# Moving the turning of the sparse matrix into the attention stage, and the graph layers' first weights ahead of their sums

**Profiler page.** The page is one execution under the profiler, slowest core; times in us unless marked ns, Lnnn a source line. Parts: engine busy times, 40 slices in busy tenths (PEclk is TensorE's granted clock), DMA queues, the critical chain, the costliest instruction groups (busy, mean ns, idle before and its releaser), DMA issues. The chain is left out here.

```text
span 3428.5 us, 43054 instructions
## 1 busy us (share of the span) xinstructions
PE 2739.4 (80%) x8578; PEld 1501.7 (44%) x8578; DVE 1633.4 (48%) x4912; ACT 1009.6 (29%) x2889; POOL 1300.8 (38%) x1400
## 2 busy tenths in 40 slices
PE   6589999826766775999899989997999966666663
PEld 5444444413333334445544554465555643333331
DVE  8399999957666666000200020005122254555555
ACT  0276666416666664000300030005111150000002
POOL 1477777627777772100000000000000007777773
PEclk9799999958676667999999999998999986767775
DMA  3255555523333331534243424330432213333332
GB/s 127 63 165 163 165 163 167 164 75 99 106 106 106 106 106 52 200 123 129 93 153 129 134 88 151 122 112 1 169 121 98 97 40 105 105 104 105 104 105 82
DMA packets 283831, 394.49 MB, mean 115 GB/s; under 512 B 50874, under 2 KB 198947, under 8 KB 283299
## 3 DMA queue, kind: packets, MB, share of 16 engines
q1 hardware_dynamic: 195684, 252.35, 22.3%
q0 software_dynamic: 58304, 119.09, 13.0%
q10 hardware_dynamic: 29692, 21.33, 2.0%
HBM read 296.59 MB, written 96.02 MB: 115 GB/s over the span
## 5 line engine op out<-in xcount | busy, mean ns | idle before, releaser
L527 POOL DMA_INDIRECT gathered_sums<-node_table,src_of_use x440 | 416.7, 947 | 1239.7 <-PEq L533 1105.9
L1131 PE MATMUL dense<-adj_tiles,acc 128*128 128x512 f32 (+2 forms) x2100 | 792.3, 539 | 7.6 <-DMA adj_tiles<-adjacency 7.6
L1131 PEld LDWEIGHTS dense<-adj_tiles,acc 128*128 128x128 f32 x2100 | 399.9, 191 | 396.6 <-issue 289.5
L539 PE MATMUL total_g<-gathered_sums,select_sums 128*128 128x256 f32 x880 | 372.4, 545 | 187.5 <-DVE select_sums L547 92.4
L1001 PE MATMUL adj<-pick_lo,pick_hi 128*128 128x200 f32 x1632 | 468.4, 370 | 54.0 <-ACT pick_hi L986 10.9
L1695 PE MATMUL total<-gathered,select 128*128 128x260 f32 x880 | 373.2, 549 | 163.5 <-DVE gathered L1710 84.1
L1672 POOL DMA_INDIRECT gathered<-z_table,src_of_use x440 | 418.3, 951 | 191.0 <-issue 88.3
L1030 POOL DMA_INDIRECT big<-src_scores,big x416 | 392.8, 944 | 164.4 <-issue 126.0
L1656 ACT ACTIVATE gathered<-gathered,xT 128x65 f32<-128x65 f32 x1320 | 361.9, 339 | 185.3 <-DMA gathered<-z_table,src_of_use 181.9
L1001 PEld LDWEIGHTS adj<-pick_lo,pick_hi 128*128 128x128 f32 x1632 | 244.9, 189 | 277.8 <-issue 260.7
L539 PEld LDWEIGHTS total_g<-gathered_sums,select_sums 128*128 128x128 f32 x880 | 192.9, 256 | 366.7 <-DVE select_sums L547 331.1
(11 more groups left out here) (277 smaller groups left out, 2105.4 us busy)
## 6 DMA issues: line engine op xcount, KB each, us to landing
adj_tiles<-adjacency SPq DMA_DIRECT2D x60, 1280.0 KB
adjacency<-run SPq DMA_DIRECT2D x612, 100.0 KB
adj_tiles<-adjacency SPq DMA_DIRECT2D x45, 960.0 KB
rows_of_matrix<-adjacency SPq DMA_DIRECT2D x20, 1280.0 KB
adjacency<-run ACTq DMA_DIRECT2D x204, 100.0 KB
rows_of_matrix<-adjacency SPq DMA_DIRECT2D x15, 960.0 KB
gathered<-z_table,src_of_use POOLq DMA_INDIRECT x440, 2.8
gathered_sums<-node_table,src_of_use POOLq DMA_INDIRECT x440, 2.7
```

The source lines that it names most:

```text
L527: pool.indirect_dma_start(gathered[:, u % RING, 0:D], None, node_d, bass.IndirectOffsetOnAxis(ap=src_of_use[:, u:u + 1], axis=0)).then_inc ...
L539: nc.tensor.matmul(total[r % SUMS][:, 0:D], select[:, r, :], gathered[:, r, 0:D], start=True, stop=True).then_inc(s_sum, 1)
L1131: last = nc.tensor.matmul(sums[(j % 2) * KC + f][:, 0:n], acc[:, t, f * P:(f + 1) * P], a_buf[:, k % ABUF, t % TSET, 0:n], start=t == 0, s ...
```

**Timings so far.**

| what | before |
|---|---|
| time, median of 3 runs | 3435.26 us (3432.12 to 3437.76) |
| profiled execution, its time | 3430.18 us |
| profiled execution, its span | 3428.5 us |
| TensorE matmul busy | 2739.4 us (80%) |
| VectorE busy | 1633.4 us (48%) |
| GpSimd busy | 1300.8 us (38%) |
| ScalarE busy | 1009.6 us (29%) |
| moved by DMA | 394.49 MB, mean 115 GB/s |

**Reference program.**

```python
# first (attention, 4 heads): scores per edge, softmax over a node's edges, then
    msg = alpha[:, None] * z[edge_src]
    outs.append(segment_sum(msg, edge_dst, num_segments=N))
...
# second: A is the weighted adjacency matrix
    h = x @ W_in + b_in
    for l in range(3):
        msgs = edge_weight[:, None] * h[col]
        pooled = segment_sum(msgs, row, num_segments=N) + h
        hid = relu(_bn_train(pooled @ W1[l] + b1[l], g1[l], be1[l]))
        rep = hid @ W2[l] + b2[l]
        h = relu(_bn_train(rep, g_out[l], b_out[l]))
...
# third: the sums with the matrix turned
    x = inputs @ W
    msgs = edge_vals[:, None] * x[edge_src]
    x = segment_sum(msgs, edge_dst, num_segments=N)
```

**Patch.** Three stages differ. In the attention, the loop over uses now also reads the matrix in blocks, transposes them on TensorE, has ScalarE copy them from PSUM and stores them as a second matrix in HBM; TensorE's and ScalarE's loops there are unrolled, VectorE's stays a loop. Also there, W_in times W1 of layer 0, and b_in times it, are computed. In the layers, the rows that are summed have already been multiplied by W1: layer 0 by the joint matrix, layers 1 and 2 in the step that turned the features back to rows, where a product with W1 stands in place of the transpositions. The sums go from PSUM through ScalarE straight to the batch norm. GpSimd adds the identity to the diagonal blocks of the matrix in SBUF after they are loaded, and TensorE waits for that. The matrix sums read the turned matrix from HBM and multiply by it.

```diff
-    units = [(c, n, f) for c, n in CHUNKS for f in range(KC)]
+    units = [(c, min(n, N - c), f) for c, n in CHUNKS for f in range(KC)]
...
+            def add_own(l, j):
+
+                c, n = CHUNKS[j]
+                for i, some in enumerate(own_tile[j]):
+                    k = (l * J + j) * SETS + i
+                    if some:
+                        pool.wait_ge(s_adj[k % ABUF], 16 * (k // ABUF + 1))
+                    for t in some:
+                        at = a_buf[:, k % ABUF, t % TSET, t * P - c:(t + 1) * P - c]
+                        nc.gpsimd.tensor_tensor(at, at, ident[:, :], ALU.add).then_inc(s_own, 1)
+
+            for l in range(LAYERS):
+                for j in range(J):
+                    add_own(l, j)
+                    if l == 0 and j < 2:
+                        weights(j)
...
-                    pe.wait_ge(s_xT, (l * J + j - 1) * KC)
+                    pe.wait_ge(s_taken, (l * J + j - 1) * KC)
                 for t in range(NT):
-                    k = (l * J + j) * SETS + t // TSET
+                    i = t // TSET
+                    k = (l * J + j) * SETS + i
                     if t % TSET == 0:
                         pe.wait_ge(s_adj[k % ABUF], 16 * (k // ABUF + 1))
+                        if own_tile[j][i]:
+                            pe.wait_ge(s_own, owns_ahead(l, j, i))
...
                     for f in range(KC):
                         last = nc.tensor.matmul(sums[(j % 2) * KC + f][:, 0:n], acc[:, t, f * P:(f + 1) * P],
-                                                a_buf[:, k % ABUF, t % TSET, 0:n], start=t == 0, stop=l > 0 and t == NT - 1)
-                        if l and t == NT - 1:
+                                                a_buf[:, k % ABUF, t % TSET, 0:n], start=t == 0, stop=t == NT - 1)
+                        if t == NT - 1:
...
-                if l:
-                    return
-                for f in range(KC):
-                    for i in range(0, n, P):
-                        last = nc.tensor.matmul(sums[(j % 2) * KC + f][:, i:min(i + P, n)],
-                                                acc[:, (c + i) // P, f * P:(f + 1) * P], ident[:, 0:min(P, n - i)],
-                                                start=False, stop=i + P >= n)
-                    last.then_inc(s_dense, 1)
-
...
-            def first_products(l, j):
-                pe.wait_ge(s_weights, 16 * LOADS * (l + 1))
-                pe.wait_ge(s_xT, (l * J + j + 1) * KC)
-                for u in range(j * KC, (j + 1) * KC):
...
             for l in range(LAYERS):
                 for j in range(J):
                     dense(l, j)
-                    if j:
-                        first_products(l, j - 1)
-                first_products(l, J - 1)
+                pe.wait_ge(s_weights, 16 * LOADED[l + 1])
...
                 for t in range(NT):
                     j = next(i for i, (c, n) in enumerate(CHUNKS) if t * P < c + n)
                     pe.wait_ge(s_relu, (l * 2 + 1) * U + (j + 1) * KC)
                     if t >= 4:
                         pe.wait_ge(s_rows, NT * l + t - 3)
                     for k in range(KC):
-                        last = nc.tensor.transpose(prod[t % 4][:, k * P:(k + 1) * P], xT[:, k, t * P:(t + 1) * P], ident[:, :])
+                        if l + 1 < LAYERS:
+                            last = nc.tensor.matmul(prod[t % 4][:, 0:D], xT[:, k, t * P:(t + 1) * P], w[:, (l + 1) % 2, 0, k, :],
+                                                    start=k == 0, stop=k == KC - 1)
+                        else:
+                            last = nc.tensor.transpose(prod[t % 4][:, k * P:(k + 1) * P], xT[:, k, t * P:(t + 1) * P], ident[:, :])
                     last.then_inc(s_back, 1)
...
+                if m == 0:
+                    act.wait_ge(s_dense, l * U + u + 1)
+                    of, done = sums[((u // KC) % 2) * KC + f], s_taken
+                else:
...
-            def take_sums(l, u):
-                (c, n), f = used(u // KC), u % KC
-                dve.wait_ge(s_dense, l * U + u + 1)
-                total = sums[((u // KC) % 2) * KC + f][:, 0:n]
-                if l:
-                    nc.vector.tensor_tensor(xT[:, f, c:c + n], total, xT[:, f, c:c + n], ALU.add).then_inc(s_xT, 1)
-                else:
-                    nc.vector.tensor_copy(xT[:, f, c:c + n], total).then_inc(s_xT, 1)
...
-            def turn(m):
-
-                j, s = units[m]
-                k = m // TSET
-                if s % TSET == 0:
-                    pe.wait_ge(s_adj[k % ABUF], 16 * (k // ABUF + 1))
-                if m >= 3:
-                    pe.wait_ge(s_moved[(m - 3) % 2], (m - 3) // 2 + 1)
-                for i in range(CHUNKS[j][1] // P):
-                    last = nc.tensor.transpose(turned[m % 3][:, i * P:(i + 1) * P],
-                                               a_buf[:, k % ABUF, i, s % TSET * P:(s % TSET + 1) * P], ident[:, :])
-                last.then_inc(s_turned, 1)
...
-            for m in range(M):
-                if m + 1 < M:
-                    turn(m + 1)
-                products(m)
...
+            for j, (c, n) in enumerate(CHUNKS):
+                for s in range(NT):
+                    k = j * SETS + s // TSET
+                    if s % TSET == 0:
+                        pe.wait_ge(s_matrix[k % ABUF], 16 * (k // ABUF + 1))
+                    if s == 0 and j >= 2:
+                        pe.wait_ge(s_out, (j - 1) * KC)
+                    used = min(n, N - c)
+                    for f in range(KC):
+                        last = nc.tensor.matmul(sums[j % 2 * KC + f][:, 0:used], big[:, s, f * P:(f + 1) * P],
+                                                a_buf[:, k % ABUF, s % TSET, 0:used], start=s == 0, stop=s == NT - 1)
+                    if s % TSET == TSET - 1:
+                        last.then_inc(s_read, 1)
...
-            for m in range(0, M, 2):
-                move(act, nc.scalar.copy, m)
...
+        def _(act):
+            for t in range(NT):
+                act.wait_ge(s_back, t + 1)
+                nc.scalar.copy(acc[:, t, 0:D], back[t % 2][:, :]).then_inc(s_rows, 1)
...
+def attention(nc, A, stage, v):
+
+
+    sb, z_d, turned_d, acc, iota, gathered, select, share, share_t, share_d, attr = (
+        v[n] for n in ("sb", "z_d", "turned_d", "acc", "iota", "gathered", "select", "share", "share_t", "share_d", "attr"))
     of_block_t, src_of_use, node_of_use = v["of_block_t"], v["src_of_use"], v["node_of_use"]
     BY_ACT_HEADS = 3
+    adj = v["adj_d"][0:NWIN * P, :].rearrange("(t p h) l -> p t (h l)", p=P, h=WHI)
+    TSET, ABUF, TBUF = 5, 3, 4
+    SETS = NT // TSET
+    units = [(j, i) for j in range(len(CHUNKS)) for i in range(NT)]
+    M = len(units)
...
+            def rows_in(k):
+
+                c, n = CHUNKS[k // SETS]
+                i = k % SETS
+                sp.dma_start(a_buf[:, k % ABUF, 0:n // P, :],
+                             adj[:, c // P:(c + n) // P, i * TSET * P:(i + 1) * TSET * P]).then_inc(s_rows[k % ABUF], 16)
+
+            for k in range(ABUF):
+                rows_in(k)
+            for m, (j, i) in enumerate(units):
+                c, n = CHUNKS[j]
+                sp.wait_ge(s_moved, m + 1)
+                sp.dma_start(turned_d[i * P:(i + 1) * P, c:c + n], across[:, m % TBUF, 0:n]).then_inc(s_kept[m % TBUF], 16)
+                if m % TSET == TSET - 1 and m // TSET + ABUF < M // TSET:
+                    rows_in(m // TSET + ABUF)
             sp.wait_ge(s_share, 16)
...
+            def scale(u):
+
+                act.wait_ge(s_gath[u % RING], u // RING * 16 + 16)
                 for q in range(BY_ACT_HEADS):
-                    ins = nc.scalar.activation(slot(r, q), slot(r, q), ACT.Copy, scale=share[:, q, bass.ds(it * RING + r, 1)])
+                    ins = nc.scalar.activation(slot(u % RING, q), slot(u % RING, q), ACT.Copy, scale=share[:, q, u:u + 1])
                 ins.then_inc(s_scaled2, 1)
+
+            def move(m):
+
+                n = CHUNKS[units[m][0]][1]
+                act.wait_ge(s_turned, m + 1)
+                if m >= TBUF:
+                    act.wait_ge(s_kept[m % TBUF], 16 * (m // TBUF))
+                nc.scalar.copy(across[:, m % TBUF, 0:n], spread[m % 2][:, 0:n]).then_inc(s_moved, 1)
...
+            for u in range(TUSES + 2):
+                if u < TUSES:
+                    scale(u)
+                if u >= 2:
+                    for m in turns_after[u - 2]:
+                        move(m)
+                if u == JOINT[0] + 4:
+                    act.wait_ge(s_joined, 1)
+                    nc.scalar.copy(w_in_t[:, :, :], mean[:, :].rearrange("p (k d) -> p k d", k=KC)).then_inc(s_joint, 1)
+                    for k in range(KC):
+                        nc.scalar.activation(b_rows[:, k, :], every[:, :], ACT.Copy, scale=b_in[:, k:k + 1]).then_inc(s_joint, 1)
+                if u == JOINT[1] + 4:
...
+            def turn(m):
+
```

(146 more changed lines are left out.)

103 lines of the change are left out of this document (55 added, 48 removed).

**Outcome.** New time over old: 0.9663, so faster.

The changed kernel took 3320.49 us (median of 4 runs, 3315.97 to 3321.02) where the kernel before took 3435.55 us: a ratio of 0.9663, 95% interval 0.9646 to 0.968, or some 115 us less. The profiled execution of the change took 3320.34 us and its span is 3318.5 us, 110.0 us under the span of before (the profiled execution of before, 3430.18 us, lay under its median, so the table holds 110 us and not 115).

The account below looks back on a forecast made before the run. GpSimd's gathers were taken to pace the attention, and a saturated TensorE the matrix sums and layers. The terms 20 - 68 - 4 - 56 = -108 us gave 3327 us, range 3270 to 3390.

Parts of the forecast that it names:

- 20 us more in the attention: Attention's loop of gathers: ScalarE's idle time holds the copies and the DMA load fits; 20 us charged for waits.
- 72 us less in the matrix sums: Matrix sums, where TensorE is saturated: 68 us less without transposes and perhaps 4 us less from clipping the last chunk.
- 68 for the transposes: Matrix sums: without transposes a pass costs 0.377 us as in the layers, not 0.474 us; 700 passes save 68 us.
- 4 for a clipped last chunk: Matrix sums: clipping the last chunk saves perhaps 4 us.
- 56 us less in the layers: Layers, TensorE saturated: removed products and evictions save time, the costlier step back to rows returns some; 56 us less.
- The work removed (first products and identity products): Layers: the first products, 67.4 us, and the identity products, 12.2 us, are gone.
- The step back to rows: After two layers: transposes of 9.26 us become products of 22.6 us for 25 tiles, so 27 us come back.
- evictions that leave the tail of each layer: Layers: VectorE's evictions leave each layer's tail, perhaps 3 us less in all.
- The additions of the identity: Layers: GpSimd's additions can run ahead of TensorE on tiles waiting in five buffers, and should hide.
- The forecast of the DMA engines' load: Attention loop: 82 MB of reads and writes add some 0.44 to the 0.40 busy; fits, with little to spare.
- The strongest case against: Attention: traffic queues before gathers, each use 1.6 us not 1.28; loop 141 us more, 3448 us; chance of slower 0.07.

**Why the sum was right, and which of its terms were off.**

The prediction was 3327 us (3270 to 3390), by three terms: 20 us more in the attention, 72 us less in the matrix sums (68 for the transposes, 4 for a clipped last chunk), 56 us less in the layers. The kernel took 3320.49 us, 115 us less than before. The main cause is that work was taken off TensorE in the two stages which it limits, and the part of it that was moved went into a stage that GpSimd paces. Each half was measured by itself: with the turning alone the kernel took 3360.9 us against 3429.91 us before (ratio 0.9795), with the layers' change alone 3391.04 us against 3436.89 us (0.9870); the two gains, 2.05% and 1.30%, add up to the 3.37% of both. In the two profiled executions the matrix sums lost 76.1 us and the layers 46.3 us, and the loop of gathers gained 4.6 us.

That the sum came out so close, 108 us forecast against the 110 us between the two profiles, is in part luck: the attention was charged 12 to 16 us too much, the layers' gain was put 10 us too high and that of the matrix sums 4 us too low, and most of these errors cancel.

**Matrix sums: 72 us were forecast, 76 us came.** The stage went from 347.6 to 271.5 us. TensorE had no free time there, so its 625 transposes were on the path in full. The forecast took a pass to cost, without them, what it costs in the layers, 0.377 us in place of 0.474 us, and the difference was right, though the two figures hold different mixes of widths. Clipping the last chunk to 309 columns gave about 6 us and not 4: from its first pass to its last it took 26.40 us, where the chunk before it, of 384 columns, took 32.59 us. The end of the stage became 1.3 us shorter (3.80 to 2.51 us from the start of the last product to that of the last transposition back). That leaves 68 to 69 us for the transposes, which had been put at 68. Without them the product fills 179.06 of 180 us, so loading the turned matrix from HBM (142 GB/s) keeps ahead of it.

**Layers: 56 us were forecast, 46 us came**, 1002.4 to 956.1 us. This term was oversized by three steps of the sum, all in the same direction.
- The work removed (first products and identity products) was put at 67.4 + 12.2 = 79.6 us, the busy time of its groups. Between the starts of the first dense product and of the second product the three layers lost 33.6, 21.5 and 21.5 us, 76.6 us in all. Passes overlap in the records: four products of 512 columns are booked at 3.60 us, but the next pass started 3.43 us after the first of them.
- The step back to rows was put at 22.6 us as a product. It took 24.4 us, so 2 x 15.2 = 30.4 us came back, not 27. Before this step TensorE stands idle for 6.29 us, waiting for ScalarE's ReLU, and it starts at half its clock: the granted clock was 0.50 from 1678 to 1682 us and 1.00 from 1686 us on, and the 22.6 us came from passes at 1.00.
- 3 us were expected from evictions that leave the tail of each layer. Nothing came: from the end of TensorE's last pass of the sums' step to the second product it was 4.62 us before and is 4.66 us after.

The additions of the identity did hide, as forecast: without them the kernel took 0.9664 of the time of before, and 0.9663 with them. They run when a tile lands, and the tiles wait in the buffers before TensorE needs them; TensorE waited for them once, at the first product, 9.00 us in place of 7.94 us without them.

**Attention: 20 us were charged, 4 to 8 us were paid.** The loop of gathers went from 562.3 to 566.9 us, and 3.2 us more lie between it and the layers. Without the reads, transposes, copies and stores the loop took 562.6 us, so the turning costs it 4.3 us. The forecast of the DMA engines' load was close, 0.84 of their time against 0.81 measured, but the waits charged for it hardly came. ScalarE's waits for gathers shrank from 181.9 to 33.3 us, as it was now occupied with 92.7 us of copies and 111.3 us of waiting for transposes while gathers landed. The loop's pace is GpSimd's: 0.95 us for a gather and 0.3 us to the next, 1.25 us of the 1.29 us.

The rest, and nearly all of the 4.6 us, lies at the loop's start. The timelines of GpSimd and VectorE there, before and then after:

```profile
767.62 3.70 DVE L1727 TENSOR_REDUCE attr_sum<-xT 125x1 f32<-125x3400 f32 x1 [4.40 <-DMA xT<-in_edge_attr]
776.66 0.94 POOL L1672 DMA_INDIRECT gathered<-z_table,src_of_use  x1 [11.54 <-PE total L1695]
...
772.99 3.69 DVE L1773 TENSOR_REDUCE attr_sum<-xT 125x1 f32<-125x3400 f32 x1 [8.08 <-DMA xT<-in_edge_attr]
782.18 0.95 POOL L1682 DMA_INDIRECT gathered<-z_table,src_of_use  x1 [14.71 <-PE total L1720]
784.54 0.95 POOL L1682 DMA_INDIRECT gathered<-z_table,src_of_use  x1 [1.41 <-PE total L1720]
```

The 21st gather is the first that needs a buffer back, and so it waits until the loop's products begin: 14.71 us in place of 11.54 us, and the 22nd 1.41 us in place of 0.30 us. From the 23rd on no gather in either kernel started more than 0.35 us after the end of the one before it, so the turning did not slow the running loop at all. At the start VectorE waited 8.08 us in place of 4.40 us for the load of the edge attributes, which is issued just ahead of the first reads of the matrix; without the turning it was 6.40 us, and the 21st gather's wait 12.20 us.

**The strongest case against, that traffic would queue in front of the gathers and slow each to 1.6 us, did not come**, and it was not near: with every block stored a second time, 320 GB/s and 0.95 of the DMA engines' time, a gather still took 572.5/440 = 1.30 us, and the kernel 0.9689 of the time of before. Single gathers did become slower. By the packets of their queue in the traces, 48 to a gather and counted off in order, the median from the start of a gather's instruction to its last packet was about 2.4 us before, 3.5 us in the change and 4.9 us with the second store. The ring hides that: a buffer is needed again only 20 gathers later, some 25 us at 1.25 us each.

The gathers run in another queue than the matrix: the software queue q0, while the matrix goes through the hardware queue q1, which moved 252.35 MB before and 334.41 MB after. The Trainium skill's page "DMA: Bandwidth & Descriptors", section "Queues, rings and completion order", says that each DMA engine takes turns between the queues that have work for it. That the gathers kept their 1.3 us while the other queue's traffic grew fits this, but no run here shows the turns themselves: with delays of 3.5 to 4.9 us the ring alone would keep that pace. A ring of another length was not tried.

What stays open: the 3.2 us between the loop's end and the layers' first product (67.1 us before, 70.3 us after) lie in normalization and loading: 0.9 us up to that stage's first transposition, 1.4 us in the wait before the layers' first product (7.59 to 9.00 us), the rest between. Other kernels of this study showed 68.2 to 71.4 us there with the identity or the turning varied, so no single cause is named.

**What to carry to other kernels.**

Work that keeps a saturated engine from ending sooner is nearly free in a stage that another engine paces, if each engine's idle time there holds it; look for that stage by what the pacing engine does per step (here 1.25 of 1.28 us), and check the other engines' idle time and the DMA share, then expect to pay a few us and not the busy time of what was moved. Size a saving in a saturated stage from start to start of the instructions around it, not from the group's busy time, which also counts the end of each block's last pass, under which the next work already runs, and put work that follows a wait at the clock that TensorE has after a wait. A small addition on an idle engine is hidden if the data already wait in buffers: 75 additions, 34 us of them, cost about 1 us.

**What the runs showed of the hardware.**

**Added work made TensorE faster in the attention.** Against the same unrolled loop without the transposes, 619 instructions more raised its busy time by only 16.6 us, as the mean granted clock of the loop rose from 0.73 to 0.84; the group of the loop's own products fell from 362.4 to 315.1 us:

```profile
L1720 PE MATMUL total<-gathered,select 128*128 128x260 f32 x880 | 315.1, 463 | 154.1 <-DVE gathered L1756 122.6 <-issue 10.2 <-ACT gathered L1644 8.6
```
```profile
L1708 PE MATMUL total<-gathered,select 128*128 128x260 f32 x880 | 362.4, 534 | 168.8 <-DVE gathered L1742 85.5 <-ACT gathered L1635 65.4 <-DVE acc L1749 9.4
```

The first is the change, the second the kernel without the turning. Means between 0.50 and 1.00 are mixtures of the two levels, 1.2 and 2.4 GHz. At the step back to rows, behind 6.29 us in which TensorE did nothing, the change's windows view shows the levels themselves (PE, PEld, DVE, ACT, POOL, clock, DMA share, GB/s):

```profile
1678.00:1682.00 4.00, 3.86 (x9) 3.17 (x10) 0.49 (x2) 4.00 (x6) 0.00 (x0) 0.50 0.00 0
...
1686.00:1690.00 4.00, 4.00 (x20) 3.51 (x20) 2.00 (x5) 0.00 (x0) 0.00 (x0) 1.00 0.00 0
```

There are 9 passes in the first stretch at 0.50, and 20 in the later one at 1.00. The Trainium skill's page "TensorE: Matmul & The Clock Gate", Part 1, says that the throttled clock is the default and that activity releases it; these rows agree.

**The DMA engines had more left than their share said.** The second store of 41 MB raised the loop's DMA time from 0.81 x 567 = 459 us to 0.95 x 573 = 544 us, 85 us of all 16 engines, where the change's 82 MB of reads and stores had added 459 - 0.41 x 563 = 228 us, 114 us per 41 MB. The packets' times in the traces show where the difference lies. The second store took 105 us of the engines' time, about what the first took (108 us; the reads 125 us), but the gathers' own packets became shorter: 245 ns each without the turning, 233 ns in the change, 212 ns with the second store, 18 us in all between the last two. At 0.99 of their time they moved 352 GB/s. The page of the kernel that stores twice shows the rate in slices of 83 us:

```profile
GB/s 123 65 160 166 162 168 167 164 66 290 349 345 358 324 297 249 114 164 131 174 50 163 138 150 79 145 141 54 111 143 135 112 65 104 105 105 104 105 105 81
```

The highest slice is 358 GB/s, in the loop of gathers. The Trainium skill's page "DMA: Bandwidth & Descriptors", section "Specifications", gives about 358 GB/s as a core's limit at HBM. Averaged over such slices no run here lies above it, but shorter stretches do, and there the measurement decides: in 16 us of the same loop it was 394 GB/s, at a share of 1.04 (a windows view: PE, PEld, DVE, ACT, POOL, clock, DMA share, GB/s).

```profile
1028.00:1044.00 16.00, 9.52 (x42) 6.78 (x41) 8.18 (x32) 9.86 (x38) 12.04 (x14) 0.79 1.04 394
```
